# Moving steps in the instruction order that interleaves two attention layers

**Profiler page.** How to read it: one execution, slowest core, us unless ns; L and a number is a source line. 1 busy time by engine, 2 the same in 40 slices (tenths; PEclk the granted TensorE clock), 3 DMA queues, 4 the chain that set the end, 5 groups by cost and what they waited for, 6 DMA issues and landing times. The chain is left out here.

```text
span 1968.5 us, 87065 instructions
## 1 busy us (share of the span) xinstructions
PE 1854.3 (94%) x33006; PEld 1408.4 (72%) x33006; DVE 1260.1 (64%) x5543; ACT 1090.5 (55%) x4105; POOL 378.4 (19%) x1398
## 2 busy tenths in 40 slices
PE   7877999999999999999978999999999999999996
PEld 4234465565646556464747999999999999999995
DVE  5545474746647475573244777777777777777767
ACT  0342737547373664737534665656565656666555
POOL 3000000000000000000001434343434343433335
PEclk7688999999999999999988999999999999999997
DMA  5221313233041322203223000000000000000002
GB/s 177 87 82 44 94 31 101 68 81 88 19 114 37 87 81 65 88 2 81 87 47 114 0 1 0 0 0 0 0 0 0 0 0 0 0 0 1 0 0 86
DMA packets 103525, 86.73 MB, mean 44 GB/s; under 512 B 15616, under 2 KB 90496, under 8 KB 103440
## 3 DMA queue, kind: packets, MB, share of 16 engines
q1 hardware_dynamic: 102416, 85.43, 15.3%
q0 software_dynamic: 384, 0.01, 0.0%
q10 hardware_dynamic: 640, 0.13, 0.0%
HBM read 60.20 MB, written 21.00 MB: 41 GB/s over the span
## 5 line engine op out<-in xcount | busy, mean ns | idle before, releaser
L1246 PE MATMUL bank_pair_A<-moving,rep 128*128 128x16 f16 x8192 | 317.9, 169 | 2.5 <-ACT bank_pair_C L1337 1.4
L1246 PE MATMUL bank_pair_B<-moving,rep 128*128 128x16 f16 x8192 | 315.4, 169 | 0.0
L1246 PE MATMUL bank_pair_C<-moving,rep 128*128 128x16 f16 x8192 | 315.4, 169 | 0.0
L1246 PEld LDWEIGHTS bank_pair_A<-moving,rep 128*128 128x128 f16 x8192 | 274.4, 96 | 14.3 <-issue 4.1
L1346 ACT ACTIVATE r_gate<-r_pre 128x16 f32<-128x16 f32 x512 | 110.5, 216 | 285.6 <-DVE r_pre L1437 285.6
L1246 PEld LDWEIGHTS bank_pair_B<-moving,rep 128*128 128x128 f16 x8192 | 258.9, 96 | 0.0
L1246 PEld LDWEIGHTS bank_pair_C<-moving,rep 128*128 128x128 f16 x8192 | 258.8, 96 | 0.0
L1233 PE MATMUL bank_pair_D<-x_part,w_in 128*128 128x256 f16 x1536 | 198.8, 275 | 7.0 <-ACT gi_rz L1373 4.4
L1034 DVE TENSOR_REDUCE head_max<-bank_pair_A 128x2 f32<-128x1024 f32 x128 | 155.9, 1218 | 56.6 <-PE bank_pair_A L579 56.4
L1437 DVE TENSOR_REDUCE r_pre<-bank_pair_A 128x16 f32<-128x32 f32 x512 | 97.9, 191 | 136.2 <-PE bank_pair_A L1246 136.2
L1128 POOL TENSOR_TENSOR x<-x,w_in 128x512 f32<-128x512 f32 x8 | 10.2, 1271 | 896.3 <-DMA w_in<-w_in 896.3
(11 more groups left out here) (262 smaller groups left out, 3764.0 us busy)
## 6 DMA issues: line engine op xcount, KB each, us to landing
rep<-parts SPq DMA_DIRECT2D x256, 64.0 KB
parts<-parts SPq DMA_DIRECT2D x48, 256.0 KB, 2.1
q_rep<-parts SPq DMA_DIRECT2D x32, 256.0 KB, 5.0
k_rep<-parts SPq DMA_DIRECT2D x64, 128.0 KB, 2.9
w_in<-in_x_dram SPq DMA_DIRECT2D x8, 512.0 KB, 3.9
x<-in_x_dram SPq DMA_DIRECT2D x8, 512.0 KB, 4.0
w_in<-w_in SPq DMA_DIRECT2D x128, 32.0 KB, 2.0
parts<-parts SPq DMA_DIRECT2D x32, 128.0 KB, 2.6
```

The source lines that it names most:

```text
L1246: last = nc.tensor.matmul(ps[part][:, o:o + 2 * B], w[:, k, (first + c) * P:(first + c) * P + P], moving[j % 2][:, k, :, :].rearrange("p s ...
```

**Starting point.**

| what | value |
|---|---|
| median of 3 executions | 1971.91 us (1970.45 to 1979.36) |
| the profiled execution, its own time | 1970.45 us |
| span of the profiled execution | 1968.5 us |
| granted TensorE clock, mean | 0.965 |
| PE (TensorE matmul) busy | 1854.3 us, 94% |
| DVE (VectorE) busy | 1260.1 us, 64% |
| ACT (ScalarE) busy | 1090.5 us, 55% |

**Reference program.**

```python
x = x + _L0_cond_ref(x, cond_2048, Wq, Wk, Wv, b)                 # attention 0: 16 heads of 16, 512 tokens
x = x + _L1_cond_ref(x, cond_2048[:, None, :], W_emb, b_emb, g_norm, W_qkv, g_q, g_k, W_out)  # attention 1
x = x + _L2_cond_ref(cond_2048, x, W_ih, W_hh, b_ih, b_hh)        # GRU over the tokens
x = x + _L3_cond_ref(x, 1, rms_weight, cond_2048, Wk, Wo, ln_gamma, ln_beta)

# attention 0
Q, K, V = (proj(Wq), proj(Wk), proj(Wv))
att = jnp.einsum('bhqd,bhkd->bhqk', Q, K) * (1.0 / math.sqrt(Dh)) + b[0]
att = jax.nn.softmax(att * m + (1.0 - m) * NEG_INF, axis=-1)
y = jnp.einsum('bhqk,bhkd->bhqd', att, V)

# attention 1
xn = _rms_norm(x, g_norm) * (1.0 + scale) + shift
q, k, v = ...                      # from xn @ W_qkv, 16 heads of 32, 256 tokens
q = _rms_norm(q, g_q)
k = _rms_norm(k, g_k)
attn = jax.nn.softmax(jnp.einsum('bhqd,bhkd->bhqk', q, k) * d ** (-0.5), axis=-1)
o = jnp.einsum('bhqk,bhkd->bhqd', attn, v)
return o + o @ W_out
```

**Patch.** In ATTEND the Q and K steps of the next batch move one unit earlier. The 16 "max1" steps, one per unit in units 15 to 30, become two per unit in units 15 to 22, and "neg1" and "row1" move from unit 31 to unit 24. In BESIDE two "max" steps are put between "tokens" and "xnT", and the one after the last "res" goes; so 26 rather than 25 of them are placed ahead of the "qk" chunks, the last falls in chunk 5 rather than 6, and by the rule in rest_order "row" then comes after chunk 7 rather than behind the "v" steps. In rest_order all four first "v" steps now stand before the last "qk" step (M8), which had two before and two behind it.

```diff
             if b + 1 < B:
                 for n in range(NC * NC):
-                    at(1 + n, ("q", n))
-                at(6, ("q_split", 0))
+                    at(n, ("q", n))
+                at(5, ("q_split", 0))
                 for n in range(NC * NC):
-                    at(10 + n, ("k", n))
-                at(13, ("k_full", 0))
-                at(15, ("k_hi", 0))
-                at(17, ("k_lo", 0))
+                    at(9 + n, ("k", n))
+                at(12, ("k_full", 0))
+                at(14, ("k_hi", 0))
+                at(16, ("k_lo", 0))
             if b >= 1:
                 for h in range(H):
-                    at(15 + h, ("max1", h))
-                at(U0 - 1, ("neg1", 0), ("row1", 0))
+                    at(15 + h // 2, ("max1", h))
+                at(24, ("neg1", 0), ("row1", 0))
...
             yield "tokens", 0
+            yield from maxes(2)
             yield "xnT", 0
             for oc in range(DC):
                 yield "res", oc
-                yield from maxes(1)
+                if oc < DC - 1:
+                    yield from maxes(1)
             yield "xT", 0
...
-            yield from (("v", n) for n in range(DC // 2))
+            yield from (("v", n) for n in range(DC))
             yield "qk", M8
-            yield from (("v", n) for n in range(DC // 2, DC))
             if last is not None and last >= M8 - 2:
                 yield "row", 0
```

**Forecast.** TensorE was taken as the attention half's limit, the GRU half as untouched. Per batch, 2.5 us gains against 3.8 us losses, less slack, left 0.5 us; over seven batches +3 us, 1974 us, range 1961 to 1985 us.

**Effect.** Slower: a run takes 1.2% more time than it did.

The changed kernel is slower: median 1997.21 us (1994.32 to 1999.86) against 1971.19 us before (four executions of each, one more of the kernel before than in its table), ratio 1.0122 with a 95% interval of 1.0103 to 1.0142. The profiled execution took 1990.01 us (span 1988.1 us, mean granted clock 0.969).

What follows compares the result with a forecast made beforehand.

Steps and rivals of the forecast that it cites:

- waits for ScalarE's exponentials: Second half of the attention units: with less work for PE, ACT sets the pace, wasting another 0.3 us per batch.
- TensorE is the limit in the units: Attention half: a pair of units repeats after 2.41 us with hardly a gap, so moved matmuls cost nothing in themselves.
- Two max1 steps per unit: Units with two max1 steps, two banks: about 3.45 us a pair, 2.4 us idle per batch; DVE's other work 0.5 us more.
- The closing steps at unit 24: End of the units: row1 at unit 24 removes nearly all of PE's 1.19 us wait for negated maxima, about 1.2 us.
- An earlier Q split: Q steps of the next batch, one unit earlier: saves perhaps 0.5 us per batch.
- Two filler steps: Before the residual, where PE waits 1.80 us for the last head group: two "max" steps fill 0.8 us.
- The fifth v matmul: Behind the last "qk" step: the fifth "v" step must wait for the logarithm with nothing covering it, 0.65 us lost.
- slack in ScalarE's queue: Deduction from the summed loss of about +1.3 us a batch, leaving say 0.5 us a batch.

**Why the prediction was wrong.**

The main cause of the outcome is the new place of the max1 steps (the row maxima of attention 1), two per unit in units 15 to 22 instead of one per unit in units 15 to 30. A unit is four score matmuls and one exponential of attention 0, and a batch has 32 of them. That edit alone, with the two closing steps at unit 24, made the kernel before 1.0111 times as slow (1993.43 us), and with it alone put back the changed kernel was at 1.0010 (1975.47 us). The whole change measured 1.0122. The prediction was 1974 us, 0.2% slower, with 1985 us as its upper end, and the measured median is 1997.21 us.

The loss has two parts. Where the steps are crowded, TensorE waits for the VectorE reduction that frees one of two banks. Where they were taken away, TensorE has too little work and waits for ScalarE's exponentials. The prediction named both, saw the first nearly in full and put the second at 0.3 us a batch, where 1.7 us were measured.

Step by step:

- TensorE is the limit in the units, so moved matmuls cost nothing in themselves: this was right of the work, misleading of its place. The max1 matmuls were the filler that kept TensorE busy while ScalarE made 0.92 us of exponential per unit. Taken out of the units after 22, they left TensorE with about 1.98 us of work in a pair of units, beside 1.84 us of exponentials plus 1.3 us for an inversion of sums in one pair of every four. The prediction gave this 0.3 us a batch. Leaving out half of the exponentials from unit 23 on gave the changed kernel back 1.7 us a batch (119.53 to 117.84 us; 1997.21 to 1983.59 us), and in the kernel before it gave nothing (ratio 0.9999). **This is the term most mis-sized.**
- Two max1 steps per unit make TensorE wait for the reductions, 3.45 us a pair in some four pairs, and VectorE's other work adds 0.5 us, together 2.9 us of idle: the mechanism was right and the size near. Three pairs hold four steps, and they took 4.11, 3.53 and 3.53 us; against 2.85 us of work in each that is 2.6 us. With each reduction cut to half its keys, 0.38 instead of 0.64 us, they took 3.57, 3.00 and 3.00 us, and the batch fell by 1.6 us, the kernel to 1979.84 us.
- The closing steps at unit 24 save 1.2 us behind the last score: too much. The prediction read the wait of TensorE for the negated maxima in batch 5, 1.19 us. It was 1.10 to 1.19 us in three batches and 0.40 us in the other four, 0.7 us on average. The stretch from the last score to the next V projection fell from 4.51 to 3.70 us in the mean of batches 1 to 6, and some 0.5 us of that is only the work of the closing matmuls, which now stands in unit 24.

```profile
471.75 0.50 PE L683 MATMUL bank_pair_D<-ident,head_max 128*16 128x128 f32 x3 [0.40 <-DVE head_max L1065]
```

- An earlier Q split saves 0.5 us: wrong in sign. With the Q and K steps alone one unit earlier the kernel before went to 1975.79 us, ratio 1.0029 (1.0012 to 1.0046). The first Q matmul stands ahead of the second score and waits 0.60 to 0.77 us for ScalarE's copy of V, and ScalarE's copy of K stands ahead of an exponential for which TensorE then waits 0.56 us. In the changed kernel the first max1 came 0.35 us later on average.
- Two filler steps, row maxima of attention 0 put before the residual matmuls, save 0.8 us: right. The wait on the residual, 1.80 us in a batch before, is gone, though the second of the two fillers now waits itself, 0.86 us, for the reduction ahead of it. From the transposes of the tokens to the residual it is 2.95 us with the two steps and 2.84 us without, so 0.76 of their 0.87 us of work was filled in.
- The fifth v matmul waits 0.65 us for the logarithm behind the last qk step: right, it waits 0.56 us. With these two terms the prediction had a net gain of 0.15 us from the transposes of the tokens to the next batch. The mean of batches 1 to 6 fell by 0.9 us. In the trace before, three of the seven batches from batch 1 on also begin with a wait for the DMA of the row maxima (0.62, 0.20 and 1.32 us); after, only batch 1 does (0.87 us). What gives the rest is open.
- The sum of the terms was +1.3 us a batch, and then 0.8 us of it was taken off as "slack in ScalarE's queue", with no row behind it. No run shows such a slack. TensorE's waits for exponentials at the scores grew from 10.2 to 14.1 us over the kernel. With the 0.8 us kept, the sum would have been 1980 us; still too low.

What this adds up to for a batch, the idle terms as measured: 2.6 us in the crowded units, 1.7 us in the emptied ones, 0.35 us at the start, less 0.7 us of wait at the end of the units and 0.9 us behind the tokens, 3.0 us where the traces have 2.8 us. The profiled spans differ by 19.6 us, the medians by 26 us. The profiled execution of the changed kernel (1990.01 us) was the fastest that was timed of it, at a mean granted clock of 0.969, where the others had 0.961 to 0.967; what sets the 6 us between is open.

The two halvings, which gave 1.6 and 1.7 us a batch, weren't run together, so that they add up is not shown. Halving the reduction wasn't run on the kernel before, where the trace shows no wait of TensorE on these reductions.

```profile
L675 PE MATMUL bank_pair_D<-k_rep,q_rep 128*128 128x256 f16 x32 | 6.1, 273 | 0.0
```

(A group of PE before, 655 to 716 us: busy time, mean ns | idle time before it. The max1 matmuls have none.)

The Trainium skill, "Perfetto Trace Analysis", section "Matmuls", says that independent groups of matmuls should rotate through PSUM banks so that the evacuation of one overlaps the next group. Here they do rotate over two; that this is enough depends on what lies between two uses of a bank. One step in each unit leaves about 1.2 us, longer than the reduction of 0.64 us; two steps in a unit don't.

**What to carry to other kernels.**

Before moving fillers to remove a wait at the end of a loop, work out each engine's load for every stretch in the new order, the emptied stretch as well as the crowded one: a filler has two costs when it is bunched, the wait for its buffers where it goes and the wait for the next slowest engine where it left. The average spacing of the fillers is not enough to judge by. Four steps in 2.85 us are one per 0.71 us, more than the 0.64 us of a reduction, and TensorE waited all the same, because they came in bunches of two and VectorE had other steps between them. A wait should be read in several turns of the loop before it enters a forecast: here it was 0.40 us in four batches and 1.1 us or more in three. And a "slack" that shrinks a forecast needs a row, as any other term.

**What the runs showed of the hardware.**

Reductions back to back on VectorE from PSUM take 0.64 us for 128x512 and 0.38 us for 128x256 of float32, so halving the elements did not quite halve the time. An exponential on ScalarE from PSUM started every 0.9 us for 128x1024 and every 0.5 us for 128x512 of float32, when they stood back to back.
